# Output evacuation order, horizontal and vertical halves of the upsampling, and the slots of the spectral pieces in a fused attention and convolution kernel

## The diff under test

ScalarE now evacuates the first three output tiles of a round before it copies the next quarter, where it copied quarters 1 and 2 before the first tile and quarter 3 before the fifth. VectorE's `up_quarter` becomes `up_across` (horizontal) and `up_down` (vertical), and `up_across` of the next quarter comes ahead of the low split of the last one. The second evacuation of `v_h` moves behind the copy of quarter 0 on ScalarE. The spectral pieces 1 to 21 each come one slot later; piece 22 now comes after three taps of the first strided convolution, and piece 23 one tap behind it.

```diff
--- before.py
+++ after.py
@@ -624,14 +624,15 @@
                         unit_half(b, u, j)
                         if j == 1 and u >= 2 and UNITS[u - 2][0] == "qk":
                             low_gram(b, QK_NO[u - 2])
-                        if j in (1, 4) and u >= SP_UNIT:
-                            spectral(b, 2 * (u - SP_UNIT) + (1 if j == 1 else 2))
+                        if j == 1 and u > SP_UNIT or j == 4 and u >= SP_UNIT:
+                            spectral(b, 2 * (u - SP_UNIT) + (0 if j == 1 else 1))
 
                 pe.wait_ge(border, b * 6 + 6)
                 pe.wait_ge(pad_l, b * 4 + 4)
                 pe.wait_ge(head_d, b * (HEAD * NUNIT) + HEAD * (NUNIT - 1))
-                half_conv(ps[:, 0, :], 0, 0, range(0, 4))
-                low_gram(b, QK_NO[NUNIT - 1] - 1) if UNITS[NUNIT - 2][0] == "qk" else None
+                half_conv(ps[:, 0, :], 0, 0, range(0, 3))
+                spectral(b, 22)
+                half_conv(ps[:, 0, :], 0, 0, range(3, 4))
                 spectral(b, 23)
                 half_conv(ps[:, 0, :], 0, 0, range(4, 9)).then_inc(cv_ps, 1)
                 low_gram(b, QK_NO[NUNIT - 1])
@@ -874,15 +875,16 @@
                     head_copy(b, u)
                     if u and UNITS[u - 1][0] == "qk":
                         tail_query(b, u - 1)
-                    if u >= SP_UNIT:
-                        spectral(b, 2 * (u - SP_UNIT) + 1)
+                    if u > SP_UNIT:
+                        spectral(b, 2 * (u - SP_UNIT))
                     if u and UNITS[u - 1][0] == "qk":
                         tail_unit(b, u - 1)
                     if u >= SP_UNIT:
-                        spectral(b, 2 * (u - SP_UNIT) + 2)
+                        spectral(b, 2 * (u - SP_UNIT) + 1)
                 u = NUNIT - 1
                 tail_squares(b, u)
                 tail_query(b, u)
+                spectral(b, 22)
                 tail_unit(b, u)
                 zhi = ring[:, 0:1024]
                 for h in range(HCH):
@@ -909,7 +911,6 @@
                 evac(v_h[:, 0:CHUNK], 2, bscaled[:, 4:5], b * 4 + 3)
                 chain(b, 1, 0)
                 act.activation(stat[:, 7:8], ident[:, 0:1], ACT.Exp)
-                evac(v_h[:, CHUNK:2 * CHUNK], 7, bscaled[:, 4:5], b * 4 + 4)
 
                 def up_high(i):
                     act.wait_ge(up_d, 1 + b * (4 * UP_STEPS) + (i + 1) * UP_STEPS)
@@ -918,16 +919,16 @@
 
                 chain(b, 1, 1)
                 up_high(0)
+                evac(v_h[:, CHUNK:2 * CHUNK], 7, bscaled[:, 4:5], b * 4 + 4)
                 chain(b, 1, 2)
-                up_high(1)
                 for c2 in range(NCH // 2):
-                    if c2 < 2:
-                        up_high(c2 + 2)
                     for s in range(4):
                         act.wait_ge(r_ps, b * 16 + c2 * 4 + (s + 1))
                         act.wait_ge(out_dma[s], b * 64 + c2 * 16 + 16)
                         act.activation(stage[:, s * CHUNK:(s + 1) * CHUNK], ps[:, OUT_BANKS[s], :], ACT.Identity,
                                        bias=bias(BO + s % 2)).then_inc(r_out, 1)
+                        if s == 2 and c2 < 3:
+                            up_high(c2 + 1)
 
 
         @block.vector
@@ -1072,7 +1073,7 @@
                 dve.scalar_tensor_tensor(y[:, 1], d34, 2.0, d12, ALU.mult, ALU.add).then_inc(head_d, 1)
                 dve.scalar_tensor_tensor(y[:, 2], s34, 4.0, s12, ALU.mult, ALU.add).then_inc(head_d, 1)
                 if u >= SP_UNIT:
-                    spectral_lo(b, 2 * (u - SP_UNIT) + 2)
+                    spectral_lo(b, 2 * (u - SP_UNIT) + 1)
                 dve.wait_ge(u_ps, u0 + 3)
                 dve.wait_ge(head_d, h0 + 4)
                 dve.tensor_tensor(y[:, 0:4:3], two(ps[:, b2, :]), two(m_zw), ALU.add).then_inc(head_d, 1)
@@ -1171,13 +1172,12 @@
                     dve.wait_ge(f_hi, 2 * b + s + 1)
                     sub(fold[s][1], ps[:, 5, 2 * P:2 * P + C], fold[s][0]).then_inc(f_lo, 1)
 
-            def up_quarter(b, q):
+            def up_across(b, q):
 
 
                 r0, r1 = UP_ROWS[q]
                 n = r1 - r0
-                k0, k1 = UP_K[q]
-                v, dx, dy = v_hw[:, r0:r1], d_x(n), d_y(k1 - k0)
+                v, dx = v_hw[:, r0:r1], d_x(n)
                 e0 = 1 + (b * 4 + q) * UP_STEPS
                 if q == 0:
                     dve.wait_ge(vl_l, b * 4 + 4)
@@ -1194,6 +1194,13 @@
                 dve.tensor_tensor(wide_e[:, r0:r1, 1:WH], wide_e[:, r0:r1, 1:WH], v[:, :, 1:WH], ALU.add).then_inc(up_d, 1)
                 dve.wait_ge(up_d, e0 + 4)
                 dve.tensor_tensor(wide_o[:, r0:r1, 0:K], wide_o[:, r0:r1, 0:K], v[:, :, 0:K], ALU.add).then_inc(up_d, 1)
+
+            def up_down(b, q):
+
+
+                k0, k1 = UP_K[q]
+                dy = d_y(k1 - k0)
+                e0 = 1 + (b * 4 + q) * UP_STEPS
                 if q:
                     dve.wait_ge(up_rest, b * 8 + 2 * q)
                 dve.wait_ge(up_d, e0 + 6)
@@ -1275,13 +1282,14 @@
                     after_qk = u and UNITS[u - 1][0] == "qk"
                     if after_qk:
                         tail(b, u - 1)
-                    if u >= SP_UNIT:
-                        spectral_lo(b, 2 * (u - SP_UNIT) + 1)
+                    if u > SP_UNIT:
+                        spectral_lo(b, 2 * (u - SP_UNIT))
                     if after_qk:
                         tail_unit(b, u - 1)
                     head(b, u)
                 u = NUNIT - 1
                 tail(b, u)
+                spectral_lo(b, 22)
                 tail_unit(b, u)
                 half = lambda z, h: z[:, h * CHUNK:(h + 1) * CHUNK]
                 for h in range(HCH):
@@ -1304,13 +1312,17 @@
                 q_lo_h(b, 1)
                 for i in (2, 3):
                     values_lo(b, i)
-                up_quarter(b, 0)
+                up_across(b, 0)
+                up_down(b, 0)
                 for step in range(4):
                     chain(b, 1, step)
                 up_lo_quarter(b, 0)
+                up_across(b, 1)
                 chain(b, 1, 4)
                 for q in range(1, 4):
-                    up_quarter(b, q)
+                    up_down(b, q)
+                    if q < 3:
+                        up_across(b, q + 1)
                     up_lo_quarter(b, q)
```

## The program it belongs to

```python
def _L0_conv_ref(x, wq, bq, wk, bk, wv, bv):          # x: (4, 256, 64, 64) float32
    ...
    scores = jnp.einsum('bdi,bdj->bij', q, k)
    attn = jax.nn.softmax(scores, axis=-1)
    out = jnp.einsum('bcj,bij->bci', v, attn)
    return out.reshape(b, c, h, w) + x

def spectral_transform(x, w1, wfu, w2):
    b, c, h, w = x.shape
    x = x.reshape(b, c, h // 2, 2, w // 2, 2).mean(axis=(3, 5))
    x = jax.nn.relu(conv2d(x, w1) * BNS)
    bb, cc, hh, ww = x.shape
    f = jnp.fft.rfft2(x, norm='ortho')
    f = jnp.stack((f.real, f.imag), axis=2).reshape(bb, 2 * cc, hh, ww // 2 + 1)
    f = jax.nn.relu(conv2d(f, wfu) * BNS)
    f = f.reshape(bb, cc, 2, hh, ww // 2 + 1)
    out = jnp.fft.irfft2(jax.lax.complex(f[:, :, 0], f[:, :, 1]), s=(hh, ww), norm='ortho')
    return conv2d(x + out, w2)

def _L1_conv_ref(...):
    ...
    x1, x2 = (x[:, :E // 2], x[:, E // 2:])
    q_l = conv2d(x1, wq, bq, pad=1) * BNS
    k_l = conv2d(x1, wk, bk, pad=1) * BNS
    v_l = conv2d(x1, wv, bv, pad=1) * BNS
    q_h = spectral_transform(x2, w_st1, w_stfu, w_st2) * BNS
    k_h = conv2d(x2, wk2, bk2, stride=2, pad=1) * BNS
    v_h = conv2d(x2, wv2, bv2, stride=2, pad=1) * BNS
    attn_h = channel_attn(q_h, k_h, v_h, temperature)
    attn_l = channel_attn(q_l, k_l, v_l, temperature)
    attn_h = upsample2x_align(attn_h)
    attn = jnp.concatenate([attn_h, attn_l], axis=1)
    return conv2d(attn, w_out, b_out)
```

## The kernel as it stood

| what | value |
|---|---|
| time, median of 3 runs | 2990.5 us (2987.47 to 2994.03) |
| the profiled execution | 2988.98 us, span 2986.9 us |
| TensorE busy | 2850.5 us, 95% of the span |
| VectorE busy | 2085.7 us, 70% |
| ScalarE busy | 1548.9 us, 52% |
| GpSimd busy | 587.1 us, 20% |
| share of TensorE in the chain that ended last | 87% |

### Its profile

One profiled execution on the slowest core, in us unless ns is written; L12 is line 12 of the kernel. 1 busy time (PEld: TensorE's weight loads), 2 busy tenths in 40 slices (PEclk: granted clock), 3 DMA queues, 4 the chain that ended last, 5 costly groups with the idle time before them and its releaser, 6 DMA issues.

```text
span 2986.9 us, 59057 instructions
## 1 busy us (share of the span) xinstructions
PE 2850.5 (95%) x20372; PEld 2659.3 (89%) x20372; DVE 2085.7 (70%) x3563; ACT 1548.9 (52%) x2770; POOL 587.1 (20%) x770
## 2 busy tenths in 40 slices
PE   6999999998899999999889999999988999999997
PEld 5899999996799999999679999999967999999996
DVE  5677777576667777767667777766766777776675
ACT  4555555533555555553455555555345555555524
POOL 2345002361300000235120000113512000011441
PEclk9999999999999999999999999999999999999999
DMA  2200000100300000010120000001011000000101
GB/s 74 79 12 8 0 0 0 55 1 12 102 1 0 0 0 0 0 55 1 35 80 1 0 0 0 0 0 55 2 62 53 1 0 0 0 0 0 55 2 57
DMA packets 22779, 59.99 MB, mean 20 GB/s; under 512 B 1890, under 2 KB 4196, under 8 KB 21348
## 3 DMA queue, kind: packets, MB, share of 16 engines
q1 hardware_dynamic: 22628, 58.14, 5.5%
HBM read 37.36 MB, written 20.77 MB: 19 GB/s over the span
## 4 chain that ended last, share of the span: by engine, by line
PE 87%; DVE 3%; issue 3%; DMA 3%; ACT 1%; POOL 1%; DVEq 0%; SPq 0%; ACTq 0%; POOLq 0%
PE ps L420 17%; PE ps L422 16%; PE ps L421 16%; PE ps L344 8%; PE ps L351 7%; PE ps L332 7%; PE ps L334 6%; PE ps L333 6%; DMA vlo<-d_store 2%; DMA image<-x 1%; DVE mx L966 1%; PE ps L462 1%; DVE vlo L936 1%; POOL image L1514 1%; PE ps L338 1%
## 5 line engine op out<-in xcount | busy, mean ns | idle before, releaser
L936 DVE TENSOR_TENSOR ring<-ps,ring 128x512 fp32r<-128x512 f32 x1084 | 739.7, 682 | 626.0 <-ACT ps L788 567.4
L420 PE MATMUL ps<-vhi,ring 128*128 128x258 f32 x4096 | 1160.2, 283 | 0.8
L422 PE MATMUL ps<-vhi,ring 128*128 128x258 f32 x4096 | 1156.7, 282 | 0.0
L421 PE MATMUL ps<-vlo,ring 128*128 128x256 f32 x4096 | 1152.6, 281 | 0.0
L787 ACT ACTIVATE ring<-ps 128x512 fp32r<-128x512 f32 x1024 | 612.4, 598 | 843.1 <-PE ps L344 843.1
L421 PEld LDWEIGHTS ps<-vlo,ring 128*128 128x128 f32 x4096 | 775.2, 189 | 44.7
L420 PEld LDWEIGHTS ps<-vhi,ring 128*128 128x128 f32 x4096 | 776.3, 190 | 36.4 <-DVE stage L1034 6.5
L422 PEld LDWEIGHTS ps<-vhi,ring 128*128 128x128 f32 x4096 | 776.0, 189 | 0.0
L788 ACT ACTIVATE ps<-ps 128x512 f32<-128x512 f32 x1024 | 608.1, 594 | 0.0
L960 DVE TENSOR_REDUCE mx<-ps 128x1 f32<-128x512 f32 x896 | 591.3, 681 | 0.2 <-PE ps L351 0.2
L344 PE MATMUL ps<-qk 128*128 (+1 forms) x1024 | 413.9, 405 | 8.9 <-DVE ring L936 6.2
(11 more groups left out here) (232 smaller groups left out, 3967.0 us busy)
## 6 DMA issues: line engine op xcount, KB each, us to landing
image<-x SPq DMA_DIRECT2D x32, 512.0 KB, 5.0
out<-stage SPq DMA_DIRECT2D x64, 256.0 KB, 2.5
vhi<-d_store SPq DMA_DIRECT2D x4, 1952.0 KB, 8.5
vlo<-d_store SPq DMA_DIRECT2D x4, 1952.0 KB, 12.8
stage<-weights SPq DMA_DIRECT2D x4, 488.0 KB, 3.8
d_store<-whi SPq DMA_DIRECT2D x1, 1952.0 KB, 6.1
d_store<-wlo SPq DMA_DIRECT2D x1, 1952.0 KB, 12.3
stage<-weights SPq DMA_DIRECT2D x6, 288.0 KB, 3.0
```

The costliest lines, as they stand in the source:

```text
L420: pe.matmul(ps[:, qt, 0:VC], hi, vhi_t[:, t, :], start=(t == 0), stop=False)
L421: pe.matmul(ps[:, qt, 0:C], hi, vlo_t[:, t, :], start=False, stop=False)
L422: last = pe.matmul(ps[:, qt, 0:VC], lo, vhi_t[:, t, :], start=False, stop=(t == NT - 1))
L936: return dve.tensor_tensor(o, a, f(b_), ALU.subtract)
```

## A guess before measuring

The prediction took TensorE, 95% busy, to bound the kernel. From 2990.5 us it took 26 for the output stage and 16 for later spectral pieces and added 14 for piece 23: 2962.5 us, range 2948 to 2977.

## Measured

About level: a run takes 0.24% less time than it did.

The changed kernel takes 2983.28 us (median of 8 runs, 2978.93 to 2988.48) against 2988.96 us before (8 runs beside them, 2986.0 to 2994.03). The ratio is 0.9976, 95% interval 0.9967 to 0.9986: it is faster, by about 7 us and clear of the noise, where 2962.5 us and a gain of 28 us were forecast. The profiled execution of the changed kernel has a span of 2982.6 us, against 2986.9 us.

What follows compares the result with a forecast made beforehand.

Steps and rivals of the forecast that it cites:

- TensorE's waits are what can be won: Whole kernel: TensorE 95% busy; winnable are its waits, 51.7 us in the output stage and 10.4 us for weights' DMA, and lowered clock.
- Output, the start of round 2: 9.4 us earlier per image: Output stage: quarter 1 is split at 2955.0, so TensorE resumes 9.4 us earlier than at 2964.4.
- quarters 2 and 3 then limit it, by some 2 us each: Output stage after TensorE resumes: quarters 2 and 3 hold it up by some 2 us each.
- a gain of 6.5 us per image, 26 in all: Output stage: net gain after low clock in new waits and stores behind loads, 6.5 us per image, 26 in all.
- its 8 us for the last image: Output stage, last image: its end moves by about 8 us, before about 1.5 us is taken back.
- The low clock behind the first wait: Output stage, first matmuls that now start cold (0.79 and 0.63 us, usually 0.39): 1 to 2 of the 8 us.
- an allowance of 1.5 us an image: Output stage: low clock in new shorter waits, and stores behind the next image's loads, take about 1.5 us back.
- Spectral pieces one slot later, the gain: 16 us: First spectral piece, some 3.2 us later: covers the 2.6 us DMA wait and about 1.5 us low clock; 4.1 per image.
- Spectral pieces one slot later, the price: 14 us: Spectral piece 23: waits about 2.4 us for piece 22's split and loses 1 more to the clock; 3.5 per image.
- The route to slower: Evacuations queueing behind loads hand back the output gain, piece 23's wait grows to 5 us: about 3000 us; slower 0.03.

## Afterwards

### Why the prediction was wrong: the output rounds gave back most of what the first copy had won

The output is worked in four rounds of four tiles. Each round needs one quarter of the upsampled values, which VectorE and GpSimd make; ScalarE then copies its high part, VectorE subtracts the low part (the split), and TensorE begins the round behind the split.

The main cause of the measured outcome: the new order let the second output round of each image start 8.7 us earlier (34.9 us over four images), but the copy of the next quarter was put behind the third tile of each round. A round's third tile then releases the copy, the copy the low split, and the split the next round. Rounds 2 to 4 grew from 77.1 to 97.6 us over the four images, and the split of the last quarter, for which the last round and the loads of the next image wait, started in the last image at 2971.84 us against 2971.44 before. As the loads of the next image wait for this split, only 2.1 us of the gain reached the next images, all three together: from the folded weights to the next image's attention it took 285.6 us, before 287.7. With the copy put behind the first tile in rounds 2 and 3 and nothing else changed, rounds 2 to 4 took 76.1 us and the kernel 2964.84 us, ratio 0.992 to before, where the change itself has 0.9976; the 287.7 us became 267.7. That one placement is worth about 17 us.

Step by step:

- **TensorE's waits are what can be won.** Right as the place to look: the waits of 51.7 us for ScalarE and 10.4 us for the weights' DMA both vanished from the profile. But waits for VectorE's low parts grew from 20.1 to 51.7 us.
- **Output, the start of round 2: 9.4 us earlier per image.** Nearly right, 8.7 us in every image. The split of quarter 1 starts 7.0 us behind the folded weights, before 8.4 us, so by the two traces some 1.4 us come from VectorE's new order and the rest from the evacuations ahead of the copies.
- **Output, "quarters 2 and 3 then limit it, by some 2 us each".** The waits were sized rightly (1.82 us each), what comes with them was not. This is the step that failed: a gain of 6.5 us per image, 26 in all, was forecast, and the output stage and what follows it gave 34.9 - 20.5 - 8.5 = 5.9 us in all. The forecast's own terms do not give its 8 us for the last image either: 9.4, less twice 2, and 1 to 2 for the cold start are 6.4 to 7.4; over four images the difference is some 4 of the 26 us. Three terms were mis-sized:
  - The low clock behind the first wait was booked as saved (1 to 2 us). It stayed: TensorE still waits 3.93 us before round 2, and its first matmuls again run at half clock, in all four images.
  - One of the two waits of 1.82 us in each image brings a second stretch of half clock, about 1.7 us (in the last image round 3 takes 7.4 us, round 4 5.8 us). By the granted clock of rounds 2 to 4 the low clock costs 14.2 us over the four images, before 8.3 us; the eight waits are 14.6 us, before 1.1 us. These make most of the 20.5 us. Only an allowance of 1.5 us an image stood for the clock and for the transfers together.
  - Between two images the changed kernel loses 8.5 us over three boundaries, counted from the last output to the next attention. The stores of round 3 and the next image's loads all start when quarter 3 is split, at 1491.6 us behind the second image, after nearly 10 us in which no transfer is issued. So a round 4 that ends earlier is followed by a longer wait for the next image. With a quarter of the store bytes this stretch fell from 186.5 to 175.5 us and the kernel to 2976.21 us, ratio 0.996 to before (0.9946 to 0.9975), so the transfers have a part in the stretch; how the 8.5 us divide between them and the late split stays open.
- **Spectral pieces one slot later, the gain: 16 us.** Right in kind, 14.0 us measured in the twelve units; the wait for the weights' DMA is covered. The low clock behind it, forecast in each image, was there in two of the four: 2.5 and 2.8 us were gained in the first two images, 4.3 and 4.4 in the others.
- **Spectral pieces one slot later, the price: 14 us.** Measured 14.0 us, and that they agree is in part luck. The last pieces of the chain, 22 and 23, now stand close together behind the last unit. Piece 23 waits 2.07 us (2.4 forecast) for the low part of piece 22, which VectorE subtracts from 2907.30 us on, behind most of the closing work (the tail) of the last unit. In three images the stretch from the first strided convolution tap to the folded weights grew by 2.8 us, of which some 0.4 are piece 22 itself, moved here from the units, and no low clock followed; in the third image it did, and the stretch grew by 5.7 us. The forecast had 2.4 and 1 in each. With the later slots alone the kernel took 2991.8 us, ratio 1.0007 with an interval from 0.9999 to 1.0016: this half of the change is worth nothing, and the output half alone has the ratio 0.9977 of the whole.
- **The route to slower.** It named evacuations that queue for their stage buffers behind the next image's loads and hand back the whole output gain. They do queue (8.39 us of waiting for a stage buffer behind the second image), but what was lost between the images is 8.5 us in all, and the larger loss, 20.5 us, lay in the rounds, which this route did not name.

Why the rival explanation falls: if the transfers between the images swallowed whatever the output stage gains, the kernel with the copy behind the first tile would have gained in the last image alone, about 6 us on the changed kernel. It gained about 17, and TensorE started the attention of the second image 4.8 us earlier and that of the fourth 14.5 us earlier.

These rows of the changed kernel give the clock: of a stretch, us, TensorE's busy time, and behind the busy times of the other engines the granted clock as a share of 2.4 GHz.

```profile
2951.10:2955.10 4.00, 0.07 (x2) 0.01 (x1) 4.00 (x8) 1.72 (x3) 0.85 (x1) 0.96 0.61 226
2955.10:2957.80 2.70, 2.70 (x6) 2.14 (x7) 2.60 (x4) 0.00 (x0) 2.05 (x2) 0.50 0.08 29
2958.20:2962.10 3.90, 3.90 (x18) 3.00 (x16) 2.06 (x6) 2.46 (x4) 0.51 (x1) 1.00 0.36 134
2964.90:2968.30 3.40, 3.40 (x10) 2.60 (x9) 1.49 (x2) 0.69 (x1) 2.34 (x2) 0.52 0.09 28
2973.40:2979.20 5.80, 5.79 (x24) 4.39 (x24) 0.00 (x0) 2.07 (x3) 0.00 (x0) 1.00 0.36 134
```

In 2.70 us at half clock (1.2 GHz, 0.50) TensorE does 6 matmuls, in 3.90 us at full clock 18. The low stretches follow the waits of 3.93 and 1.82 us; the second 1.82 us wait, before 2973.40, was followed by none. In the third image it is the other way round: round 3 runs at full clock (5.8 us) and round 4 has the low stretch (7.4 us). The same view of rounds 2 to 4 of the last image, before and in the changed kernel:

```profile
2964.40:2983.54 19.14, 18.53 (x72) 14.35 (x72) 5.97 (x12) 9.78 (x15) 2.59 (x2) 0.93 0.52 192
2955.09:2979.19 24.10, 20.45 (x72) 15.51 (x72) 10.02 (x15) 9.24 (x13) 5.54 (x4) 0.87 0.30 113
```

The Trainium skill's page "TensorE: Matmul & The Clock Gate", section "HAM oscillation — how this bites in real kernels", says that a wait inside a loop can send the clock down so that every pass pays the warm-up again. The trace agrees for two of the three waits of this stage (0.50 and 0.52) and not for the third (1.00).

What stays open: whether issuing the stores of round 3 ahead of the gated load would win back the time between the images was not tried, and neither was piece 22 in its old slot with the others one slot later. The two parts of the output change, the evacuations ahead of the copies and the horizontal part ahead of the split, were not run apart.

### What to carry to other kernels

When a copy that feeds the next round is moved behind evacuations, ask which tile of this round now releases it: follow copy, split and next round once around, and compare that loop with the round itself. Here the loop took 9.0 and 9.2 us and the round 5.8 us. Place the copy at the first point where its input is ready and its successor is still in time, here behind the first tile and not the third (ratio 0.992 against 0.9976). A wait that is shortened need not save the low clock behind it: here 12.6 us became 3.9 us and the half clock stayed. And a shift along a dependent chain that frees its head must be checked at its tail, where here it cost 14 us, as much as it had brought.

### What the runs showed of the hardware that was not expected

A wait of about 2 us may or may not be followed by half clock, at the same place in the same program. In the changed kernel TensorE waits 2.07 or 2.08 us before spectral piece 23 in every image. In the third image the clock then falls (0.59, first row); in the last it does not (1.00, second row):

```profile
2165.50:2170.00 4.50, 3.94 (x16) 3.65 (x17) 1.80 (x3) 0.54 (x1) 0.00 (x0) 0.59 0.00 0
2907.48:2911.98 4.50, 3.94 (x22) 3.34 (x23) 2.48 (x4) 0.63 (x1) 0.00 (x0) 1.00 0.00 0
```

In the third image the stretch from the first strided convolution tap to the folded weights took 47.1 us, against 44.2 us in the other three images: 2.9 us for the same wait. The kernel with the later slots alone, the one with the copy behind the first tile and the one that stores a quarter of the bytes have the same wait in each image; of these twelve stretches six took 44.2 us, five 47.1 and one 45.6.

A VectorE operation of 0.41 us took 1.37 us while GpSimd worked. The horizontal part (`up_across`) of quarter 2 now runs beside GpSimd's addition for quarter 1 (first row), where the same line for quarter 1 ran with GpSimd idle:

```profile
2950.45 1.50 POOL L1526 TENSOR_TENSOR image<-image 128x512 f32<-128x512 f32 x1 [0.18 <-POOL image L1523]
...
2944.97 0.41 DVE L1188 TENSOR_TENSOR image<-image 128x248 f32<-128x248 f32 x1
...
2950.85 1.37 DVE L1188 TENSOR_TENSOR image<-image 128x248 f32<-128x248 f32 x1
```

The Trainium skill's page "GPSIMD Engine Reference", section "1. Specifications", says that GpSimd shares its SBUF interfaces with VectorE and contends with VectorE instructions that have two SBUF inputs, as this one has; the rows agree. The low split of quarter 1 behind it started at 2953.57 us, 0.5 us after the copy that it needs had ended.
